# Reordering one stage of a decoder kernel: where cross-attention does its row maxima, statistics, layer norm and output product

**Profile.** The page is one execution under the profiler, slowest core; times in us unless marked ns, Lnnn a source line. Parts: engine busy times, 40 slices in busy tenths (PEclk is TensorE's granted clock), DMA queues, the critical chain, the costliest instruction groups (busy, mean ns, idle before and its releaser), DMA issues. The chain is left out here.

```text
span 2511.3 us, 44358 instructions
## 1 busy us (share of the span) xinstructions
PE 2277.0 (91%) x14032; PEld 1456.4 (58%) x14033; DVE 1438.1 (57%) x3747; ACT 1163.5 (46%) x2731; POOL 741.6 (30%) x848
## 2 busy tenths in 40 slices
PE   7999999888886799899999999889986799999998
PEld 5444554445555566543333333345556699999997
DVE  4676766345875444577777776366655643343343
ACT  1666666523442463267777776523321133333332
POOL 3111111043431321233332231054421333333333
PEclk9999999899998899999999999999985999999999
DMA  6344434113221310323333333100019022222221
GB/s 160 104 132 126 133 122 125 52 57 126 73 76 42 100 52 1 94 73 98 110 100 98 104 98 93 55 9 9 9 56 364 14 38 35 35 36 35 35 36 23
DMA packets 160823, 197.00 MB, mean 78 GB/s; under 512 B 27238, under 2 KB 121104, under 8 KB 160528
## 3 DMA queue, kind: packets, MB, share of 16 engines
q1 hardware_dynamic: 145008, 175.47, 22.4%
q0 software_dynamic: 13680, 17.84, 4.3%
q10 hardware_dynamic: 1968, 1.60, 0.4%
HBM read 124.83 MB, written 70.12 MB: 78 GB/s over the span
## 5 line engine op out<-in xcount | busy, mean ns | idle before, releaser
L485 ACT ACTIVATE self_probs<-self_score_ps 128x512 f32<-128x512 f32 (+3 forms) x1024 | 479.6, 516 | 263.4 <-PE self_score_ps L856 152.5
L653 DVE TENSOR_REDUCE self_neg_max<-self_max_ps 128x1 f32<-128x512 f32 x512 | 328.6, 685 | 129.3 <-PE self_max_ps L842 125.7
L842 PE MATMUL self_max_ps<-self_k_stack,self_q_stack 96*128 96x512 bf16 (+3 forms) x1024 | 349.2, 343 | 32.8 <-DVE self_neg_max L650 21.8
L853 PE MATMUL self_score_ps<-self_q_stack,self_k_stack 99*128 99x512 bf16 (+3 forms) x1024 | 346.5, 346 | 15.8 <-ACT self_probs L485 15.3
L2727 ACT ACTIVATE x_stream<-experts_up_ps,experts_bias_now 128x128 f32<-128x128 f32 x568 | 161.9, 368 | 387.5 <-PE experts_up_ps L2948 387.5
L650 DVE CUSTOM_DVE_ANT_0 self_masked<-self_max_ps,self_later 128x128 f32<-128x128 f32 (+3 forms) x512 | 234.9, 488 | 127.6 <-PE self_max_ps L842 120.2
L2948 PEld LDWEIGHTS experts_up_ps<-experts_tileT,x_stream 128*128 128x128 f32 x2272 | 266.6, 193 | 5.1 <-issue 1.6
L2948 PE MATMUL experts_up_ps<-experts_tileT,x_stream 128*128 128x128 f32 x2272 | 267.0, 276 | 1.2 <-DVE x_stream L2864 1.2
L2958 PE MATMUL experts_down_ps<-experts_down,x_stream 128*128 x1136 | 256.8, 379 | 0.0
L853 PEld LDWEIGHTS self_score_ps<-self_q_stack,self_k_stack 99*128 99x128 bf16 x1024 | 99.4, 98 | 251.2 <-ACT self_probs L485 182.5
L867 PE MATMUL self_out_ps<-self_probs,self_values 128*32 128x512 f32 (+3 forms) x2048 | 236.0, 533 | 6.4 <-ACT self_o_raw L471 4.4
(11 more groups left out here) (334 smaller groups left out, 3852.7 us busy)
## 6 DMA issues: line engine op xcount, KB each, us to landing
self_parts_dram<-self_parts SPq DMA_DIRECT2D x64, 384.0 KB, 2.7
self_q_stack<-self_parts_dram SPq DMA_DIRECT2D x384, 64.0 KB, 2.3
self_k_stack<-self_parts_dram SPq DMA_DIRECT2D x360, 64.0 KB, 2.3
self_out_dram<-self_o_raw SPq DMA_DIRECT2D x60, 256.0 KB, 2.2
crossx_out_dram<-crossx_o_raw SPq DMA_DIRECT2D x16, 512.0 KB, 2.7
experts_up<-moe_up_dram SPq DMA_DIRECT2D x8, 1024.0 KB, 8.2
experts_down<-moe_down_dram SPq DMA_DIRECT2D x8, 1024.0 KB, 10.7
self_o_now<-self_out_dram SPq DMA_DIRECT2D x30, 256.0 KB
```

The costliest lines, as they stand in the source:

```text
L485: act.activation(probs[:, i % 8, 0:w], score_ps[:, (16 * n + i) % 3, 0:w], ACT.Exp).then_inc(exp_done, 1)
L653: dve.tensor_reduce(neg_max[:, n % 2, t, h:h + 1], max_ps[:, i % 2, 0:w], AX, ALU.max, negate=True).then_inc(max_read, 1)
L842: last = pe.matmul(max_ps[:, i % 2, 0:w], q_stack[0:ROWS, h, P * t:P * t + P], k_stack[0:ROWS, h, 0:w], start=True, stop=True)
L853: last = pe.matmul(score_ps[:, m % 3, 0:w], k_stack[0:KROWS, head, P * j:P * j + P], q_stack[0:KROWS, head, S - w:S], start=True, stop=not ...
```

**Timings so far.**

| quantity | value |
|---|---|
| time, median of 3 (range) | 2513.05 us (2507.97 to 2514.73) |
| profiled execution: its own time / its span | 2513.05 us / 2511.3 us |
| granted TensorE clock, whole span | 0.956 |
| TensorE, VectorE, ScalarE, GpSimd busy over the span | 91%, 57%, 46%, 30% |
| within 1680 to 1840 us, PE busy in each 20 us | 19.1 to 20.0 us, granted clock 1.00 |
| the same stretch, VectorE busy in each 20 us | 10.2 to 14.0 us |
| VectorE reciprocal (L1201) / aggregate of the statistics (L1158, x4) | 0.25 us / 0.36 us |
| GpSimd shift (L1051) / inverse deviation (L1032, L1034) | 3.62 us / 0.23 and 1.04 us |

**Task.**

```python
Q = _split_heads(query @ WQ_w.T + WQ_b)      # query = _layernorm(x), (8, 512, 256)
K = _split_heads(key @ WK_w.T + WK_b)        # key = value = ctx, (8, 64, 256)
V = _split_heads(value @ WV_w.T + WV_b)
scores = jnp.einsum('bhqd,bhkd->bhqk', Q, K) / sqrt(16) + attention_mask[:, None, :, :]
attn = jax.nn.softmax(scores, axis=-1)
out = jnp.einsum('bhqk,bhkd->bhqd', attn, V)
x = x + out.transpose(0, 2, 1, 3).reshape(8, 512, 256) @ WO_w.T + WO_b
```

**Patch.** Three orders are changed in `cross_attention`; no operation is added, removed or resized. On TensorE the fourth maxima product of item b+1 comes ahead of the second half of item b-1's output product. On GpSimd the inverse deviation of item b+3 goes from behind the first shift to the end of the iteration. On VectorE `normalise(b-1, 2)` goes behind `maxima(b+1, 1)`; the fourth maxima and then the statistics go behind `normalise(b, 0)` and ahead of `add(b-1, 1)`; the layer norm goes to the end of the iteration. The list `uses` keeps its order, as `M` is not in it.

```diff
--- before.py
+++ after.py
@@ -982,7 +982,7 @@
             steps += [("q", b + 2, 1)] * next2 + [("M", b + 1, 2)] * more + [("ob", b - 1, 1)] * last + [("PV", b, 0)]
             steps += [("e", b - 1, 0)] * last
             steps += [("S", b, 3)]
-            steps += [("ot", b, 0)] + [("e", b - 1, 1)] * last + [("M", b + 1, 3)] * more
+            steps += [("ot", b, 0)] + [("M", b + 1, 3)] * more + [("e", b - 1, 1)] * last
             steps += [("ot", b, 1)] + [("v", b + 1, 0)] * more
             return steps
 
@@ -1070,14 +1070,14 @@
                 for b in range(B):
                     if b + 1 < B:
                         shift(b + 1, 0)
-                    if b + 3 < B:
-                        inverse_deviation(b + 3)
                     if b + 2 < B:
                         add_bias(b + 2)
                     if b + 3 < B:
                         spread_keys(b + 3)
                     if b + 1 < B:
                         shift(b + 1, 1)
+                    if b + 3 < B:
+                        inverse_deviation(b + 3)
             @block.scalar
             def _(act):
                 act.preload_act_table_set("natural_log_exp_and_others")
@@ -1228,28 +1228,27 @@
                     more, next3 = b + 1 < B, b + 3 < B
                     if more:
                         maxima(b + 1, 0)
-                    if b >= 1:
-                        normalise(b - 1, 2)
                     if more:
                         maxima(b + 1, 1)
                     if b >= 1:
+                        normalise(b - 1, 2)
                         normalise(b - 1, 3)
-                    if next3:
-                        statistics(b + 3)
                     if more:
                         maxima(b + 1, 2)
                     if b >= 1:
                         add(b - 1, 0)
                     normalise(b, 0)
+                    if more:
+                        maxima(b + 1, 3)
+                    if next3:
+                        statistics(b + 3)
                     if b >= 1:
                         add(b - 1, 1)
-                    if next3:
-                        layer_norm(b + 3)
-                    if more:
-                        maxima(b + 1, 3)
                     normalise(b, 1)
                     if more:
                         valued(b + 1)
+                    if next3:
+                        layer_norm(b + 3)
                 normalise(B - 1, 2)
                 normalise(B - 1, 3)
                 add(B - 1, 0)
```

**Outcome.** New time over old: 1.0143, so slower.

The changed kernel takes 2546.51 us (median of 4, 2542.6 to 2554.04) against 2513.12 us before (median of 4): 33.4 us more, ratio 1.0143 with a 95% interval of 1.0118 to 1.0167. That is outside the range of the forecast; its direction was right.

A forecast was written before the change was run, and what follows sets the result against it. The prediction took TensorE to bound the stage, with slack on VectorE and GpSimd. Bank waits of 13 + 6 = 19 us, added to the 2513.12 us before, were given as 2531 us, range 2521 to 2541.

The forecast's parts named there:

- The main cause: On VectorE: some readers now free a `general` bank later, so TensorE waits; 19 us slower in sum, chance of slower 0.83.
- First term: Query product waits for the bank `normalise(b-1, 2)` reads behind `maxima(b+1, 1)`: about 2.7 us in five items, 13 us.
- Second term: Value product waits for the bank `add(b-1, 1)` reads behind maxima and statistics: 2.4 us in four items, net 6 us.
- Third step: Layer norm behind the late inverse deviation: should just be ready at the next xt, TensorE being held up already; nothing added.
- The step that failed most: Whole stage: no work changes, so the loss is the sum of waits alone, 13 + 6 = 19 us.
- The other side: Later steps' slack absorbs the bank waits and the 5.2 us go too: 2508 us; faster by over 0.3% given 0.05.

**Why the direction was right and the size too small.**

The kernel became 33.4 us slower because VectorE frees two PSUM banks too late for TensorE: 24.4 us more of waits, and 7.6 us lost because TensorE's clock stood at half after five of them. The forecast said 18 to 19 us, and at most 28. (Its terms add up to 2532 us, where it says 2531.)

**The main cause, right.** The forecast said that VectorE now reads two PSUM banks too late, so that TensorE, which has no slack in this stage, waits for them. It does. Moving only `normalise(b-1, 2)` behind `maxima(b+1, 1)` took the kernel from 2511.62 to 2529.5 us, with five new waits of 2.68 us ahead of the query product; moving only that back in the changed kernel took 15.8 us off its loss of 33.4. With `add` ahead of the statistics as well, the wait of the value product fell from 2.45 to 0.88 us in four items and another 6.1 us went (2529.23 to 2523.12 us); only 0.6 us of that was fewer waits, as the layer norm was now waited for, and most came with the clock, which no longer fell. The last 11.5 us stay with both readers early.

**First term, right.** The query product, 2.7 us in five items, 13 us; measured 2.68 us in five items, 13.4 us. (Its own working, a bank free near 1746.2 for a product at 1743.42, gives 2.8.)

**Second term, right for one item and short in the sum.** The value product, 2.4 us in four items less 0.9 us that each covers of the old wait for the normalised output, 6 us; measured 2.45 us in four items. But the two items without statistics also wait, 0.88 us each for the maxima alone, so the product waits 11.6 us in all, and only 3.2 us of the old waits for the normalised output went. Net 8.4 us.

**Third step, wrong for the first item.** The layer norm, behind the late inverse deviation, was to cost nothing, as TensorE is held up already. That holds where the value product's wait comes ahead of it. The first item has no such wait, as there is no output product of an earlier item, and there TensorE waited 2.6 us for the layer norm. With both bank readers put early, the layer norm was waited for five times, 7.4 us: a third cost, hidden behind the second. By the timeline it is the inverse deviation's new place behind the second shift (3.62 us); it was not tested by a run of its own.

**The step that failed most: waiting was priced at its length alone.** The sum was one of waits, at an unchanged clock. The granted clock, 1.00 through the steady part before, fell to the 1.2 GHz level at the end of five of the new waits, and the matmuls behind them ran up to twice as long (the value product 2.08 us in place of 1.03). With TensorE kept busy by dummy matmuls in those waits, the clock stayed up and the part of the stage that holds them was 7.6 us shorter, though the readers stood at the same places of VectorE's order. That is a missing term of 7.6 us, the largest single part of the 14.4 us by which the loss exceeded 19.

The trace bears out what the Trainium skill says in "TensorE: Matmul & The Clock Gate", section "A second HAM failure mode: psum-queue depth-cycling": short idle times of TensorE between groups of matmuls, in a bf16 kernel that cycles through PSUM banks, make its clock go back and forth, at a cost in throughput. Here, in float32, it went to half at waits of 2.45 to 2.68 us. The same page, in "Part 1: The HAM clock gate", says that the stretches over which the clock's monitor looks at activity run freely, not tied to the kernel's start; the traces agree in so far as equal waits of 2.68 us were followed by a low stretch once in five times in the changed kernel and never in five in the kernel with `normalise` alone late.

**The sum, put right.** New waits 13.4 + 11.6 + 2.6 us, less 3.2 us of old ones: 24.4 us. Low clock: 7.6 us. Together 32.0 us. The stage became 33.4 us longer, and in truth by some 35.1, as the kernel before happened to have a low stretch of its own in the last output products (5.36 us, against 3.69 us changed). The 3.1 us left are what twelve new waits would cost beyond their length at 0.26 us each, an estimate from the kernel with `normalise` alone late (2.94 us more per item for a wait of 2.68 us); it was not isolated further.

**The other side, not seen.** The forecast left a chance that later waits absorb the new ones, down to 2508 us. They absorbed 3.2 us. TensorE had little later in the item to catch up with: before, it waited for VectorE only 7.4 us in all from the steady part on, and 4.2 us of those remained.

**What to carry to other kernels.**

When an engine without slack alternates between two buffers, ask of each reordering on the other engines which reader frees the buffer, and count from its release to the next write; bringing one result forward is worth nothing if a release falls behind it. Count every item of the loop, the ones with parts left out too, and look for a second chain that the first wait covers, since it comes out when the first is mended. Where the waiting engine is TensorE, put the risk of stretches at half clock on top of the waits: here they were 7.6 us on 24.4 us.

**What was not expected of the hardware.**

A wait of 2.45 us was enough for the granted clock to read 0.50 for some 3 us from about its end on, at the value product four times of four in the changed kernel and three of four with `normalise` put back, while 2.68 us at the query product did it once in five, and 2.55 us at the layer norm's transposes not at all. With `normalise` put back the clock fell also just behind a wait of 1.55 us. Length alone did not decide it. The four of the changed kernel came 34.1 us apart with the same work between them, so they are hardly four independent cases, and 7.6 us is what this execution paid, not a fixed price of the order. Eight or nine dummy matmuls, which left waits of 0.67 us, were enough that it no longer happened there in the one execution traced.

A matmul group behind a wait costs about 0.26 us beyond the wait itself, by the distance between query products (30.71 against 27.77 us for a wait of 2.68 us): while TensorE runs without a break, its groups overlap in part (the transposes behind a query product start 0.16 us before its modelled end), and a wait ends that overlap. That it is this overlap is read from the start times and was not tested apart.
